# Local attention over 64 tokens: new tiling, rotation from PSUM and written-out units

## The chip, the cores and the metric

The kernel runs on one core of a Trainium2 chip. The metric is the device time of one execution in microseconds. Three executions of the kernel before took 5803.2, 5806.18 and 5810.18 us; their median is 5806.18.

## What is computed

A stack of four stages over 4 sequences of 1024 tokens with 128 features: a latent attention, six layers of local attention with window 32 and 16 heads ("L0"), a recurrent block, and two layers of local attention with window 64 and 8 heads ("L1"). Each local layer is followed by a gated feed-forward block. This is the attention of L1, cut to what matters:

```python
h = shift_token(x)                       # second half of the features from the token before
q, k, v = split(h @ wqkv)                # 8 heads of 64
q = l2norm(q) * qs;  k = l2norm(k) * ksc
q = q * cos * scale + rotate_half(q) * sin * scale
k = k * cos / scale + rotate_half(k) * sin / scale
# blocks of 64 tokens: each looks at itself and at the block before
sim = einsum('bhwid,bhwjd->bhwij', bq * 8, bk)      # 64 queries x 128 keys
mask = (i < j) | (i > j + 64) | (j == -1)
attn = softmax(where(mask, -max, sim))
x = x + einsum('bhwij,bhwjd->bhwid', attn, bv) @ wo
```

## The kernel before

The residual stream lies in SBUF with features on the partitions (`xa`, `xb`, 128 x 4096). A local family is run by `windowed_family` in `build` (L2166): it copies the masks, clears the key and value buffers (L2187, L2188), scales the rotation tables on POOL, and then runs, per layer, the attention phase, a norm phase and a feed-forward phase, with a barrier between them. L0 goes to `Banded.phase` (L960), L1 to `Windowed.phase` (L497) with G = 1 and W = 64.

In `Windowed.phase` a unit is one tile of 128 tokens with all 8 heads; a layer of L1 has 32 units. Each engine runs its own queue of steps in a hardware loop over 4 sequences and 2 bodies of 4 units (L798 to L809, L829 to L842, L860 to L870, L887 to L894), some units ahead of or behind the loop's index, and semaphores order them. A unit goes through these steps:

- ScalarE stages the shifted tile (`act_stage`, L617 to L619). TensorE projects q and k (`pe_qk`, L537), ScalarE squares them (L626), VectorE sums the squares (L679). POOL clamps (L745), ScalarE makes a first guess of the inverse root with Ln and Exp (L631, L635), POOL refines it by one Newton step (L751 to L761).
- VectorE multiplies q and k by that inverse, from PSUM to SBUF (`dve_norm`, L686). Then VectorE rotates q (`dve_q`, L693, L695 twice, L707) and POOL rotates k (`pool_rotate`, the same lines of `cos_sin` and L773), all from SBUF.
- TensorE transposes both (L555), ScalarE copies q once and k in two halves (L642, L644, L645), the keys into a block layout in which the other head's rows are zero.
- The scores (`pe_scores`, L564 to L574) are full 128x128 products per pair of heads, own mask first, and over the first 64 queries' prior block again 128x64 products, with its own mask.
- VectorE takes maxima and subtracts (L715, L719), ScalarE takes Exp (L659), VectorE sums and inverts (L725, L728), POOL divides (L778). TensorE transposes the weights (L584), ScalarE copies them (L666). The value products (L597, L598) read the tile and a copy `vc` with the prior rows, which ScalarE makes (L653 to L655). ScalarE copies the output (L672), TensorE projects it (L605), VectorE adds it to the stream (L738).

All products are fp32, which TensorE runs as two passes, so each matmul other than a transpose has two records. The masks are bf16.

`Banded` handles L0 with 64 units a layer (128 tokens, 8 of 16 heads). Its units are written out in Python, each engine with its own order (L1287 to L1328). It rotates q and k on VectorE straight from PSUM (`dve_rope`, L1174, L1178), adds the two parts on POOL (L1244) and normalises there afterwards (L1250). Scores are 64x32 tiles (L1043) on masks of the same shape (L1030), values 64x64 tiles (L1080), and SyncE moves value rows between partitions by DMA (`sp_shift`, L1266 to L1268).

## Time and profile before

| what | value |
| --- | --- |
| median of three executions | 5806.18 us |
| the profiled execution | 5802.89 us |
| its span, first to last instruction | 5801.1 us |
| mean granted TensorE clock | 0.947 of full speed |
| busy: TensorE / VectorE / ScalarE / POOL | 88% / 67% / 62% / 53% |

All rows come from the one profiled execution, so parts and sums are compared with its 5802.89 us. The engines' shares are means over four stages with different limits; for a change in one stage they say little, and the stage has to be looked up by itself. In all views PE is TensorE's matmuls, PEld its weight loads, DVE VectorE, ACT ScalarE, SP SyncE; L with a number is a line of the kernel. Groups in a timeline are merged: one row can stand for several passes.

### The profile page before, as it was taken

The page shows a single profiled execution, that of the slowest core. Times are in us where ns is not written, and L with a number is a line of the kernel's source. Part 1 is how long each engine was busy: PE and PEld are TensorE (multiplying, and loading weights), DVE is VectorE, ACT ScalarE, POOL GpSimd, SP SyncE. Part 2 cuts the span into 40 slices and gives each one's busy share as a digit, 9 for nine tenths or more (in the row PEclk, how much of TensorE's full clock was granted, in tenths as well). Part 3 has the DMA queues.
Part 4 walks back from the last instruction along what each step waited for, and adds up shares of the span by engine and source line. Part 5 has one row for each costly group of instructions (what it writes and reads, how often), then busy time and mean ns, then how long its engine had stood idle before and what let it go on. Part 6 is the DMA issues. An engine that isn't in the chain of part 4 may idle for free. (4 is left out here: it accounts for less than half of the span.)

```text
span 5801.1 us, 199092 instructions
## 1 busy us (share of the span) xinstructions
PE 5121.4 (88%) x78922; PEld 3310.7 (57%) x78922; DVE 3881.1 (67%) x6073; ACT 3591.2 (62%) x8150; POOL 3063.2 (53%) x3879
## 2 busy tenths in 40 slices
PE   3888889988998899989998999889987778888888
PEld 1333466665666466646664666556664346654665
DVE  2777677755775577647773777467753558866884
ACT  2566667755776477647773777467752336654663
POOL 0000078845885488728881888368840026634661
PEclk7899999999999999999998999999998789999999
DMA  2101111111111011101110111111110010000000
GB/s 88 30 24 29 44 36 39 38 33 28 38 38 42 20 38 39 34 27 38 38 39 24 37 38 38 29 34 38 39 36 21 0 39 0 0 8 4 0 0 37
DMA packets 156323, 174.61 MB, mean 30 GB/s; under 512 B 47663, under 2 KB 117196, under 8 KB 153932
## 3 DMA queue, kind: packets, MB, share of 16 engines
q1 hardware_dynamic: 155468, 162.75, 10.3%
q8 instruction: 593, 9.72, 0.7%
q14 instruction: 262, 2.15, 0.1%
HBM read 45.00 MB, written 8.39 MB: 9 GB/s over the span
## 5 line engine op out<-in xcount | busy, mean ns | idle before, releaser
L1244 POOL TENSOR_TENSOR arena<-arena 128x1024 f32<-128x1024 f32 x384 | 905.2, 2357 | 622.7 <-DVE arena L1178 367.0
L1162 ACT ACTIVATE arena<-psum 64x256 f32<-64x256 f32 x1536 | 580.3, 378 | 402.9 <-PE psum L1080 389.6
L1002 PE MATMUL psum<-arena 128*128 128x512 f32 x1536 | 747.8, 610 | 77.2 <-ACT arena L1107 53.8
L1250 POOL TENSOR_TENSOR arena<-arena,att_rinv 128x1024 f32<-128x1024 f32 x384 | 730.8, 1903 | 30.0
L493 POOL TENSOR_TENSOR arena<-arena,att_scale_qk 128x352 f32<-128x352 f32 x80 | 71.2, 930 | 1229.1 <-PEq L2175 594.4
L1193 DVE TENSOR_REDUCE att_mx<-psum 128x8 f32<-128x512 f32 x384 | 265.6, 692 | 643.8 <-PE psum L1043 643.8
L1174 DVE TENSOR_TENSOR arena<-psum,arena 128x1024 f32<-128x1024 f32 x384 | 466.7, 1215 | 101.8 <-ACT arena L1113 101.8
L1178 DVE TENSOR_TENSOR arena<-psum,arena 128x512 f32<-128x512 f32 x768 | 491.1, 681 | 0.0
L1080 PEld LDWEIGHTS psum<-arena 64*64 64x64 f32 x24576 | 400.0, 136 | 157.6 <-issue 157.4
L342 PE MATMUL psum<-hn,ffn_w 128*114 (+3 forms) x972 | 452.5, 617 | 32.0 <-ACT L360 32.0
L1089 PE MATMUL psum<-arena 128*128 128x128 f32 x3072 | 456.8, 293 | 19.9 <-ACT arena L1162 19.9
L1709 DVE TENSOR_REDUCE arena<-psum 128x1 f32<-128x512 f32 (+3 forms) x768 | 380.3, 551 | 135.0 <-PE psum L1612 110.1
L1186 DVE TENSOR_REDUCE att_ssq<-arena 128x16 f32<-128x1024 f32 x384 | 464.1, 1209 | 0.0
L1080 PE MATMUL psum<-arena 64*64 64x32 f32 x24576 | 442.4, 221 | 10.3 <-issue 8.4
L1013 PE MATMUL psum<-ident,arena 128*128 128x128 f32 x3072 | 420.4, 280 | 25.4 <-POOL arena L1250 25.4
L1002 PEld LDWEIGHTS psum<-arena 128*128 128x128 f32 x1536 | 268.7, 195 | 282.6 <-issue 223.9
L1255 POOL TENSOR_TENSOR arena<-arena,att_rden 128x512 f32<-128x512 f32 x384 | 400.4, 1043 | 45.6 <-DVE att_rden L1207 45.6
L1685 ACT ACTIVATE arena<-psum 128x512 f32<-128x512 f32 (+3 forms) x768 | 323.1, 493 | 155.9 <-PE psum L1663 91.7
L1062 PE MATMUL psum<-arena 128*64 128x256 f32 x3072 | 419.4, 394 | 0.0
L1089 PEld LDWEIGHTS psum<-arena 128*128 128x128 f32 x3072 | 382.2, 195 | 55.4 <-ACT arena L1162 21.3
L1113 ACT ACTIVATE arena<-psum 128x1024 f32<-128x1024 f32 x384 | 386.4, 1006 | 15.0 <-PE psum L1002 15.0
L1145 ACT ACTIVATE arena<-psum 128x512 f32<-128x512 f32 x384 | 229.8, 599 | 259.1 <-PE psum L1052 257.1
(220 smaller groups left out, 11408.5 us busy)
## 6 DMA issues: line engine op xcount, KB each, us to landing
arena<-arena SPq DMA_DIRECT2D x768, 64.0 KB, 2.0
arena<-arena SPq DMA_DIRECT2D x1536, 32.0 KB, 2.2
arena<-parts SPq DMA_DIRECT2D x384, 32.0 KB
arena<-in_L_wqkv SPq DMA_DIRECT2D x7, 1536.0 KB, 7.3
xres<-xa SPq DMA_DIRECT2D x32, 256.0 KB, 2.3
parts<-arena SPq DMA_DIRECT2D x16, 384.0 KB, 2.9
arena<-in_L_wo SPq DMA_DIRECT2D x7, 512.0 KB, 7.1
arena<-in_rope_L SPq DMA_DIRECT2D x2, 1408.0 KB, 6.3
```

What stands on the lines that cost most here:

```text
L342: nc.tensor.matmul(bank[0:HC[c], c, :], s.w1[:, off[which] + HO[c]:off[which] + HO[c] + HC[c]], m.hn[:, at], start=True, stop=True, skip_g ...
L1002: mm = nc.tensor.matmul(ps[:, side, :], s.h[:, tile % NT, :], att.wqkv[:, at:at + GW], start=True, stop=True, skip_group_check=True)
L1013: mm = nc.tensor.transpose(bank[:, c * P:(c + 1) * P], s.qkr[:, n % 2, side, c * P:(c + 1) * P], m.ident[:, :])
L1062: mm = nc.tensor.matmul(ps[HD * p:HD * (p + 1), 2, b * GW // 2:(b + 1) * GW // 2], s.h[:, tile % NT, HD * b:HD * (b + 1)], att.wqkv[:, at: ...
L1080: mm = nc.tensor.matmul(ps[out, 5 + p, at:at + 32], v, s.et[rows, c, 32 * b:32 * (b + 1)], start=True, stop=True, skip_group_check=True)
L1089: mm = nc.tensor.matmul(p_wo, att.wo[:, 4 * split(n)[1] + c, :], s.ot[:, c, :], start=c == 0, stop=True, skip_group_check=True)
L1162: ins = nc.scalar.activation(dst, src, ACT.Copy)
L1174: nc.vector.tensor_tensor(s.cos[:, :, :].rearrange("p a (h d) -> p a h d", d=HD), src, tabs[:, :, 0, :].unsqueeze(2).to_broadcast([P, 2, G ...
L1178: ins = nc.vector.tensor_tensor(to[:, :, :, a * H2:(a + 1) * H2], src[:, :, :, (1 - a) * H2:(2 - a) * H2], tabs[:, :, 1, a * H2:(a + 1) * ...
L1186: nc.vector.reduce_sum(s.ssq[:, :], s.sq[:, :].rearrange("p (h d) -> p h d", d=HD), AX_X).then_inc(s.s_squares_summed, 1)
L1244: nc.gpsimd.tensor_tensor(flat(s.qkr[:, n % 2, :, :]), flat(s.cos[:, :, :]), flat(s.sin[:, :, :]), ALU.add).then_inc(s.s_rotated, 1)
L1250: nc.gpsimd.tensor_tensor(qk, qk, s.rinv[:, :].unsqueeze(2).to_broadcast([P, 2 * GH, HD]), ALU.mult).then_inc(s.s_normalised, 1)
```

## The change

`Windowed` is cut down to the tables and small buffers (`Tables`), its phase goes, and a new class `Paired` runs L1. It has the form of `Banded`, with G = 1:

- Rotation of q and k by VectorE straight from PSUM (`dve_rope`, three instructions as in L1174 and L1178), the addition and the normalisation by POOL (`pool_rotate`, `pool_normalise`, as L1244 and L1250).
- Scores in 64x64 tiles: rows by head parity, columns by query block. Four masks of 64x64 on 512 columns and 16 products on 128 columns, which take a block's own and prior keys in one product. The keys are copied by one instruction.
- Values as 16 products of 128x64 on 64 columns; odd blocks read the value tile, even blocks a shifted copy that SyncE makes with two DMAs a unit. ScalarE's two `vc` copies go.
- PSUM is laid out anew: values and value projection share bank 2, half of the transposed weights share bank 4 with the transposed keys.
- Units written out in Python in a new order; the staging of the last feature column only at a sequence's start.
- `dve_sums`, `dve_weight_sums`, `act_squares`, `act_guess`, `act_exp`, `pool_clamp`, `pool_newton` and `pool_divide` do what they did, with waits that begin at unit 0. The masks that are loaded shrink to three kinds of 128 columns.

```diff
-class Windowed:
+class Tables:
...
+class Paired:
+    U = 4
+    G = 1
+    NT = 3
+    W = 64
+    def __init__(self, m, att):
+        self.m, self.att = m, att
+        sb, sem = m.sb, m.sem
+        top = att.tables_end
+        self.kt, top = m.carve(top, [P, 2048])
+        self.vt, top = m.carve(top, [P, self.U, GW])
+        self.vs, top = m.carve(top, [P, 2, GW])
+        self.h, at = m.carve(0, [P, self.NT, P])
+        self.sq, at = m.carve(at, [P, 2 * GW])
+        self.cos, at = m.carve(at, [P, 2, GW])
+        self.sin, at = m.carve(at, [P, 2, GW])
+        self.qkr, at = m.carve(at, [P, 2, 2, GW])
+        self.qt, at = m.carve(at, [P, 4, P])
+        self.e, at = m.carve(at, [P, 2, GH, P])
+        self.et, at = m.carve(at, [P, GH, P])
+        self.ot, at = m.carve(at, [P, 4, P])
+        assert at <= SCRATCH
+        self.ssq, self.lnv, self.y0, self.t1, self.t2, self.t3, self.rinv = att.ssq, att.lnv, att.y0, att.t1, att.t2, att.t3, att.rinv
+        self.mx, self.den, self.rden = att.mx, att.den, att.rden
+        self.mask = att.mask_p[:, :, :].rearrange("p t d -> p (t d)")[:, 0:3 * P].rearrange("p (k t) -> p k t", k=3)
...
+        ps = m.psum
+        p_qk, p_v, p_qt, p_kt = ps[:, 0:2, :], ps[:, 2, :], ps[:, 3, :], ps[:, 4, :]
+        p_wo, p_ot = ps[:, 3, 0:P], ps[:, 2, :]
+        p_s = ps[:, 5:7, :].rearrange("p b (c t) -> p b c t", t=P)
...
+        def k_place(n, block):
+            b = (2 * n + block) % 4
+            return 512 * (b % 2) + 256 * (b // 2)
+        def pe_qk(pe, n):
+            done(pe, s.s_tile_staged, n)
+            done(pe, s.s_squared, n - 1)
+            done(pe, s.s_roped, n - 1)
+            for side in range(2):
+                at = side * GW
+                mm = nc.tensor.matmul(ps[:, side, :], s.h[:, n % NT, :], att.wqkv[:, at:at + GW], start=True, stop=True, skip_group_check=True)
+            mm.then_inc(s.s_projected, 1)
+        def pe_transpose(pe, n):
+            done(pe, s.s_normalised, n)
+            done(pe, s.s_q_copied, n - 1)
+            done(pe, s.s_k_copied, n - 1)
+            done(pe, s.s_output_added, n - 3)
+            done(pe, s.s_weights_copied, n - 2)
+            for side, bank in ((0, p_qt), (1, p_kt)):
+                for c in range(4):
+                    mm = nc.tensor.transpose(bank[:, c * P:(c + 1) * P], s.qkr[:, n % 2, side, c * P:(c + 1) * P], m.ident[:, :])
+            mm.then_inc(s.s_transposed, 1)
+        def pe_scores(pe, n):
+            done(pe, s.s_less_maxima, n - 1)
+            done(pe, s.s_q_copied, n)
+            done(pe, s.s_k_copied, n)
+            for i in range(2):
+                kind = 2 if i == 0 and n % TILES == 0 else i
+                for p in range(2):
+                    rows = slice(HD * p, HD * (p + 1))
+                    nc.tensor.matmul(ps[W * i:W * (i + 1), 5 + p, :], m.ident_bf[rows, rows], s.mask[rows, kind:kind + 1, :].to_broadcast([HD, 4, P]),
+                                     start=True, stop=True, skip_group_check=True)
+            for c in range(4):
+                for i in range(2):
+                    even, odd = (i, i - 1) if i == 0 else (i - 1, i)
+                    at, to = k_place(n, even), k_place(n, odd)
+                    step = to - at
+                    at += W * c
+                    for p in range(2):
+                        rows = slice(HD * p, HD * (p + 1))
+                        keys = s.kt[rows, at:at + 2 * step].rearrange("p (s x) -> p s x", s=2)[:, :, 0:W]
+                        mm = nc.tensor.matmul(ps[W * i:W * (i + 1), 5 + p, P * c:P * (c + 1)], s.qt[rows, c, W * i:W * (i + 1)], keys,
+                                              start=False, stop=True, skip_group_check=True)
+            mm.then_inc(s.s_scores, 1)
+        def pe_transpose_weights(pe, n):
+            done(pe, s.s_weights_divided, n)
+            done(pe, s.s_weights_copied, n - 1)
+            done(pe, s.s_k_copied, no_later(n + 1))
+            for h in range(GH):
+                mm = nc.tensor.transpose(ps[:, 4 if h < 4 else 7, P * (h % 4):P * (h % 4 + 1)], s.e[:, n % 2, h, :], m.ident[:, :])
+            mm.then_inc(s.s_weights_transposed, 1)
+        def pe_v(pe, n):
+            done(pe, s.s_v_copied, n - 1)
+            done(pe, s.s_output_copied, n - 3)
+            nc.tensor.matmul(p_v, s.h[:, n % NT, :], att.wqkv[:, 2 * GW:3 * GW], start=True, stop=True, skip_group_check=True).then_inc(s.s_v_projected, 1)
+        def pe_values(pe, n):
+            shifted(pe, n)
+            done(pe, s.s_weights_copied, n)
+            done(pe, s.s_v_copied, no_later(n + 2))
+            done(pe, s.s_output_copied, n - 1)
+            for c in range(4):
+                for i in range(2):
+                    for p in range(2):
+                        h = 2 * c + p
+                        v = s.vt[:, n % U, HD * h:HD * (h + 1)] if i else s.vs[:, n % 2, HD * h:HD * (h + 1)]
+                        mm = nc.tensor.matmul(ps[HD * p:HD * (p + 1), 2, P * c + W * i:P * c + W * (i + 1)], v, s.et[:, h, W * i:W * (i + 1)],
+                                              start=True, stop=True, skip_group_check=True)
+            mm.then_inc(s.s_values_weighted, 1)
+        def pe_project_out(pe, n):
+            done(pe, s.s_output_copied, n)
+            done(pe, s.s_q_copied, no_later(n + 2))
+            done(pe, s.s_output_added, n - 1)
+            for c in range(4):
+                mm = nc.tensor.matmul(p_wo, att.wo[:, c, :], s.ot[:, c, :], start=c == 0, stop=True, skip_group_check=True)
+            mm.then_inc(s.s_output_projected, 1)
+        def act_stage(act, n):
+            slot, t = n % NT, n % TILES
+            col = X0 + n * P
+            done(act, s.s_projected, n - NT)
+            done(act, s.s_v_projected, n - NT)
+            nc.scalar.activation(s.h[0:64, slot, :], m.xa[0:64, col:col + P], ACT.Copy)
+            if t:
+                nc.scalar.activation(s.h[64:P, slot, :], m.xa[64:P, col - 1:col + P - 1], ACT.Copy).then_inc(s.s_tile_staged, 1)
+            else:
+                nc.scalar.activation(s.h[64:P, slot, 1:P], m.xa[64:P, col:col + P - 1], ACT.Copy)
+                nc.scalar.activation(s.h[64:P, slot, 0:1], m.xa[64:P, col - 1:col], ACT.Copy, scale=att.keep[64:P, 0:1]).then_inc(s.s_tile_staged, 1)
...
+        def act_qk(act, n):
+            done(act, s.s_transposed, n)
+            done(act, s.s_scores, n - 1)
+            nc.scalar.activation(flat(s.qt[:, :, :]), p_qt, ACT.Copy).then_inc(s.s_q_copied, 1)
+            k = s.kt[:, 0:1024].rearrange("p (s i c t) -> p s i c t", s=2, i=2, c=4)
+            nc.scalar.activation(k[:, :, n % 2, :, :].rearrange("p s c t -> p c s t"), p_kt.rearrange("p (c s t) -> p c s t", c=4, s=2),
+                                 ACT.Copy).then_inc(s.s_k_copied, 1)
+        def act_weights(act, n):
+            done(act, s.s_weights_transposed, n)
+            done(act, s.s_values_weighted, n - 1)
+            nc.scalar.activation(flat(s.et[:, 0:4, :]), ps[:, 4, :], ACT.Copy)
+            nc.scalar.activation(flat(s.et[:, 4:8, :]), ps[:, 7, :], ACT.Copy).then_inc(s.s_weights_copied, 1)
+        def act_v(act, n):
+            done(act, s.s_v_projected, n)
+            done(act, s.s_values_weighted, n - U)
+            shifted(act, n - U + 1)
+            nc.scalar.activation(s.vt[:, n % U, :], p_v, ACT.Copy).then_inc(s.s_v_copied, 1)
+        def act_out(act, n):
+            done(act, s.s_values_weighted, n)
+            done(act, s.s_output_projected, n - 1)
+            nc.scalar.activation(flat(s.ot[:, :, :]), p_ot, ACT.Copy).then_inc(s.s_output_copied, 1)
+        def dve_rope(dve, n):
+            tile = n % TILES
+            done(dve, s.s_squared, n)
+            done(dve, s.s_rotated, n - 1)
+            src = p_qk.rearrange("p a (h d) -> p a h d", d=HD)
+            tabs = att.rope_l[:, :, tile:tile + 1, :].rearrange("p (a f) t d -> p a f (t d)", a=2)
+            nc.vector.tensor_tensor(s.cos[:, :, :].rearrange("p a (h d) -> p a h d", d=HD), src,
+                                    tabs[:, :, 0, :].unsqueeze(2).to_broadcast([P, 2, GH, HD]), ALU.mult).then_inc(s.s_cos, 1)
+            to = s.sin[:, :, :].rearrange("p a (h d) -> p a h d", d=HD)
+            for a in range(2):
+                ins = nc.vector.tensor_tensor(to[:, :, :, a * H2:(a + 1) * H2], src[:, :, :, (1 - a) * H2:(2 - a) * H2],
+                                              tabs[:, :, 1, a * H2:(a + 1) * H2].unsqueeze(2).to_broadcast([P, 2, GH, H2]), ALU.mult)
+            ins.then_inc(s.s_roped, 1)
...
+        def dve_maxima(dve, n):
+            done(dve, s.s_scores, n)
+            done(dve, s.s_less_maxima, n - 1)
+            mx = s.mx[:, :].rearrange("p (b c) -> p b c", b=2)
+            nc.vector.reduce_max(mx, p_s, AX_X).then_inc(s.s_maxima, 1)
+            done(dve, s.s_maxima, n)
+            done(dve, s.s_weights_transposed, n - 2)
+            to = s.e[:, n % 2, :, :].rearrange("p (c b) t -> p b c t", b=2)
+            nc.vector.tensor_tensor(to, p_s, mx.unsqueeze(3).to_broadcast([P, 2, 4, P]), ALU.subtract).then_inc(s.s_less_maxima, 1)
...
+        def sp_shift(sp, n):
+            done(sp, s.s_v_copied, n)
+            done(sp, s.s_values_weighted, n - 2)
+            sp.dma_start(s.vs[0:W, n % 2, :], s.vt[0:W, n % U, :]).then_inc(s.s_v_shifted[n % 2], 16)
+            sp.dma_start(s.vs[W:P, n % 2, :], s.vt[W:P, (n - 1) % U, :]).then_inc(s.s_v_shifted[n % 2], 16)
+            @block.tensor
+            def _(pe):
+                for i in range(-2, UNITS + 3):
+                    unit(pe_transpose, pe, i - 1)
+                    unit(pe_values, pe, i - 3)
+                    unit(pe_scores, pe, i - 1)
+                    unit(pe_v, pe, i)
+                    unit(pe_transpose_weights, pe, i - 2)
+                    unit(pe_project_out, pe, i - 3)
+                    unit(pe_qk, pe, i + 2)
+            @block.scalar
+            def _(act):
+                act.preload_act_table_set("natural_log_exp_and_others")
+                for i in range(-2, UNITS + 2):
+                    unit(act_stage, act, i + 2)
+                    unit(act_v, act, i)
+                    unit(act_weights, act, i - 2)
+                    unit(act_exp, act, i - 1)
+                    unit(act_squares, act, i + 2)
+                    unit(act_qk, act, i)
+                    unit(act_guess, act, i + 1)
+                    unit(act_out, act, i - 2)
+            @block.vector
+            def _(dve):
+                for i in range(-2, UNITS + 3):
+                    unit(dve_add, dve, i - 3)
+                    unit(dve_sums, dve, i + 1)
+                    unit(dve_weight_sums, dve, i - 1)
+                    unit(dve_rope, dve, i + 2)
+                    unit(dve_maxima, dve, i)
+            @block.gpsimd
+            def _(pool):
+                for i in range(UNITS + 2):
+                    unit(pool_normalise, pool, i - 1)
+                    unit(pool_rotate, pool, i)
+                    unit(pool_clamp, pool, i)
+                    unit(pool_divide, pool, i - 2)
+                    unit(pool_newton, pool, i)
...
-                        nc.vector.memset(att.kt[:, :, :, :, :], 0.0)
-                        nc.vector.memset(att.v[:, :, :, :], 0.0)
+                        nc.vector.memset(pair.kt[:, :], 0.0)
+                        nc.vector.memset(pair.vt[:, :, :], 0.0)
...
-                    att.phase(G, c["window"], sp_work=load_ffn)
+                    pair.phase(sp_work=load_ffn)
```

## Rows read from the trace of the kernel before

**Rows 1.** Source view: first and last instructions of the 64-token layers, L617 and L738.
```profile
L617 ACT ACT_TABLE_LOAD  x2: 1283/1283/1283, 4723.7 to 5247.3; - x2
...
L738 DVE TENSOR_TENSOR xb<-psum,xa x66: 280/280/292, 4766.9 to 5670.9; 128x128 f32 x64, 128x128 f32<-128x128 f32 x2
```

**Rows 2.** Windows: us, busy us (instructions) of each engine, granted clock, DMA.
```profile
4900.00:4996.20 96.20, 84.35 (x674) 59.19 (x673) 84.39 (x89) 63.22 (x129) 63.75 (x80) 1.00 0.00 0
2002.50:2122.50 120.00, 117.31 (x2676) 82.84 (x2675) 92.96 (x145) 93.08 (x226) 101.43 (x128) 1.00 0.15 38
```

**Rows 3.** Waits, 4900 to 4996.2: total us, times, longest.
```profile
ACT arena L626 <- PE psum L537: 23.0, 8, 2.9
...
DVE arena L686 <- POOL att_rinv L761: 8.5, 8, 1.1
```

**Rows 4.** Groups by line and form, 4900 to 4996.2: count, busy us, mean ns.
```profile
L695 DVE TENSOR_TENSOR arena<-arena 128x256 f32<-128x256 f32 x16 | 18.8, 1213 | 0.0
...
L778 POOL TENSOR_TENSOR arena<-arena,att_rden 128x1024 f32<-128x1024 f32 x8 | 15.2, 1896 | 0.0
...
L686 DVE TENSOR_TENSOR arena<-psum,att_rinv 128x1024 f32<-128x1024 f32 x8 | 9.8, 1225 | 8.5 <-POOL att_rinv L761 8.5
...
L707 DVE TENSOR_TENSOR arena<-arena 128x512 f32<-128x512 f32 x8 | 8.8, 1100 | 0.3
...
L693 DVE TENSOR_TENSOR arena<-arena 128x512 f32<-128x512 f32 x8 | 7.6, 945 | 1.6 <-DVE arena L686 1.6
```

**Rows 5.** Groups by line and form, 32-token stage, 2002.5 to 2122.5.
```profile
L1244 POOL TENSOR_TENSOR arena<-arena 128x1024 f32<-128x1024 f32 x16 | 37.7, 2359 | 11.0 <-issue 11.0
...
L1178 DVE TENSOR_TENSOR arena<-psum,arena 128x512 f32<-128x512 f32 x32 | 20.5, 681 | 0.0
...
L1174 DVE TENSOR_TENSOR arena<-psum,arena 128x1024 f32<-128x1024 f32 x16 | 19.4, 1215 | 0.0
```

**Rows 6.** The page's DMA issues: count, KB each, median us to landing.
```profile
arena<-arena SPq DMA_DIRECT2D x768, 64.0 KB, 2.0
```

**Rows 7.** Timeline, 4984.5 to 4998: start us, us, engine, line.
```profile
4984.51 1.06 ACT L666 ACTIVATE arena<-psum 128x512 f32<-128x512 f32 x2
...
4985.51 0.34 PE L597 MATMUL psum<-arena 128*64 128x64 f32 x4
...
4986.37 0.34 PE L598 MATMUL psum<-arena 128*64 128x64 f32 x4
...
4987.63 0.38 PE L564 MATMUL psum<-att_mask,ident_bf 128*128 128x512 bf16 x1 [0.92 <-ACT arena L645]
...
4991.37 1.98 PE L537 MATMUL psum<-arena 128*128 128x512 f32 x4
...
4993.19 1.05 PE L605 MATMUL psum<-arena 128*128 128x128 f32 x8
...
4993.40 1.03 ACT L626 ACTIVATE arena<-psum 128x1024 f32<-128x1024 f32 x1 [2.86 <-PE psum L537]
...
4994.09 1.04 PE L584 MATMUL psum<-ident,arena 128*128 128x128 f32 x8
```

**Rows 8.** Timeline of the 32-token stage, 1998.4 to 2018.
```profile
2000.95 0.85 PE L1043 MATMUL psum<-arena 64*32 64x64 f32 x64
...
2001.73 1.16 PE L1089 MATMUL psum<-arena 128*128 128x128 f32 x8
...
2004.27 1.13 PE L1080 MATMUL psum<-arena 64*64 64x32 f32 x64
...
2005.34 1.09 PE L1013 MATMUL psum<-ident,arena 128*128 128x128 f32 x8
```

**Rows 9.** Source view of L1102 and L1216, 3780 to 4400 (sixth 32-token layer).
```profile
L1102 ACT ACT_TABLE_LOAD  x1: 1283/1283/1283, 3785.7 to 3785.7; - x1
...
L1216 DVE TENSOR_TENSOR xb<-psum,xa x32: 280/280/292, 3821.3 to 4288.3; 128x128 f32<-128x128 f32 x32
```

**Rows 10.** Timeline of the filling, 4724 on.
```profile
4725.83 3.78 PE L537 MATMUL psum<-arena 128*128 128x512 f32 x4 [15.98 <-ACT arena L619]
```

More of the change, by code:

```diff
@@ L409, in __init__ @@
         self.tables_end = top
-        self.mask = sb("att_mask", [P, P], BF16)
         self.mask_p = sb("att_mask_prior", [P, ROPE_TILES, HD], BF16)
         self.keep = sb("att_keep", [P, ROPE_TILES])
-        self.h, at = m.carve(0, [P, U, P])
-        self.sq, at = m.carve(at, [P, 2 * GW])
         self.ssq = sb("att_ssq", [P, 2 * GH])
@@ L432, in __init__ @@
-        self.vc, top = m.carve(top, [P, 2, GH, HD])
         self.mx = sb("att_mx", [P, GH])
-        self.e, at = m.carve(at, [P, 2, GH, P])
-        self.et, at = m.carve(at, [P, GH, P])
         self.den = sb("att_den", [P, GH])
         self.rden = sb("att_rden", [P, GH])
-        self.ot, at = m.carve(at, [P, 4, P])
-        assert at <= SCRATCH
-        self.s_tile_staged = sem("att_tile_staged")
-        self.s_q_k_projected = sem("att_q_k_projected")
-        self.s_v_projected = sem("att_v_projected")
@@ L443, in __init__ @@
-        self.s_squared = sem("att_squared")
-        self.s_squares_summed = sem("att_squares_summed")
-        self.s_sums_clamped = sem("att_sums_clamped")
-        self.s_sums_ln = sem("att_sums_ln")
-        self.s_norm_guess = sem("att_norm_guess")
-        self.s_newton1 = sem("att_newton1")
-        self.s_newton2 = sem("att_newton2")
-        self.s_newton3 = sem("att_newton3")
-        self.s_norm_inverse = sem("att_norm_inverse")
-        self.s_q_k_normalised = sem("att_q_k_normalised")
@@ L453, in __init__ @@
-        self.s_q_cos = sem("att_q_cos")
-        self.s_q_sin = sem("att_q_sin")
-        self.s_q_rotated = sem("att_q_rotated")
-        self.s_k_cos = sem("att_k_cos")
-        self.s_k_sin = sem("att_k_sin")
-        self.s_k_rotated = sem("att_k_rotated")
-        self.s_q_k_transposed = sem("att_q_k_transposed")
-        self.s_q_copied = sem("att_q_copied")
-        self.s_k_copied = sem("att_k_copied")
-        self.s_v_copied = sem("att_v_copied")
-        self.s_scores = sem("att_scores")
@@ L474, in __init__ @@
-        self.s_output_projected = sem("att_output_projected")
-        self.s_output_added = sem("att_output_added")
         self.s_loaded = sem("att_loaded")
@@ L2031, in shape_constants @@
         W = c["window"]
-        lag = i[:, None] - i[None, :]
-        own = np.where((lag >= 0) & (lag <= W), 0, MASKED)
-        prior = np.full((P, ROPE_TILES, HD), OFF)
-        prior[0:W, :, 0:W] = np.where(i[:W, None] <= i[None, :W], 0, MASKED)[:, None, :]
-        prior[:, [0, TILES]] = OFF
+        prior = np.zeros((P, ROPE_TILES, HD))
         if W == 32:
@@ L2043, in shape_constants @@
             prior[0:32, [0, TILES], 32:64] = OFF
-            own = np.zeros((P, P))
-        out["masks_" + name] = np.concatenate([own, prior.reshape(P, -1)], 1).astype(f)
+        else:
+            k, q = i[None, :] % W, i[:, None] % W
+            after_query, before_window = np.where(k > q, MASKED, 0), np.where(k < q, MASKED, 0)
+            slot = i[None, :] // W
+            kinds = [np.where(slot == 0, after_query, before_window), np.where(slot == 1, after_query, before_window),
+                     np.where(slot == 0, after_query, OFF)]
+            prior.reshape(P, -1)[:, 0:3 * P] = np.concatenate(kinds, 1)
+        out["masks_" + name] = prior.reshape(P, -1).astype(f)
         half = np.arange(0, HD, 2, dtype=f)
@@ L2118, in build @@
         m = Machine(nc, ctx)
-        norm, ffn, att, mla, gru = Norm(m), Ffn(m), Windowed(m), Mla(m), Gru(m)
-        band = Banded(m, att)
+        norm, ffn, att, mla, gru = Norm(m), Ffn(m), Tables(m), Mla(m), Gru(m)
+        band, pair = Banded(m, att), Paired(m, att)
         loaded = ctx.enter_context(nc.semaphore("loaded"))
@@ L2150, in build @@
         m.phase_end()
-        masks = P + ROPE_TILES * HD
+        masks = ROPE_TILES * HD
         def family_arrays(pre):
@@ L2177, in _ @@
                 def _(act):
-                    nc.scalar.activation(att.mask[:, :], m.hn[:, 0:P], ACT.Copy)
-                    nc.scalar.activation(att.mask_p[:, :, :], m.hn[:, P:masks].rearrange("p (t d) -> p t d", d=HD), ACT.Copy)
+                    nc.scalar.activation(att.mask_p[:, :, :], m.hn[:, 0:masks].rearrange("p (t d) -> p t d", d=HD), ACT.Copy)
                 @block.vector
```

456 lines of the change are left out of this document (123 added, 333 removed).

## The prediction, made before the change was run

> **What bounds the kernel now.** The change touches only the attention over 64 tokens, so the first thing to read is where that stage lies. The source view of the first and the last step of a layer gives it [rows 1]: each layer begins with a table load (4723.7 and 5247.3 us) and ends with the last addition into the stream (5670.9 plus 0.3). The second layer's stage is 423.9 us long; the first is its twin, so about 848 us, 14.6% of the span, can change. Everything else is left out of the sum.
>
> Inside, the windows view [rows 2] shows one stretch of the steady stage: 96.20 us, in which the squares on ScalarE ran 8 times [rows 3], so one unit (128 tokens) takes 12.02 us. With 32 units a layer is 31 x 12.02 = 372.6 plus 51.3 us of filling and draining. Per unit VectorE is busy 84.39/8 = 10.55 us, TensorE 10.54, POOL 7.97, ScalarE 7.90, at a granted clock of 1.00 [rows 2]. Two engines are nearly full, and the page's totals can't say which decides. The waits can [rows 3]: VectorE waits once a unit, 1.1 us, for POOL's inverse norm (L761), and that inverse is computed from the sums VectorE itself made (L679). So the ring is VectorE: its queue of 10.55 us, plus the 1.1 us and small gaps in which the norm goes through POOL and ScalarE. TensorE has slack before it.
>
> Then the groups of that stretch [rows 4] say why VectorE is that full: L695, 256 columns from SBUF, takes 1213 ns, while the 32-token stage's L1178, 512 columns from PSUM, takes 681 [rows 5]. The query's rotation competes with POOL's.
>
> **The change, part by part.** It puts this stage into the form of the 32-token stage (Banded), whose rows thus price most steps.
>
> VectorE. Removed per unit: normalising (L686, 1.225), cosine (L693, 0.945), two halves of the sine (L695, 2 x 1.213), the addition (L707, 1.100), 5.70 us [rows 4]. Added: rotation straight from PSUM of q and k, as L1174 and L1178: 1.215 + 2 x 0.681 = 2.58 us [rows 5]. Maxima, subtraction, sums and addition stay. 10.55 - 5.70 + 2.58 = 7.43 us.
>
> POOL. The rotated key's steps go; what remains is the 32-token stage's queue (addition of cosine and sine, L1244, 2.36; normalising; division; five small steps), 101.43/16 = 6.34 us a unit, with a division of twice the size, half of L778's 1.90 more: 7.3 us, against 7.97 now [rows 2, 4, 5].
>
> ScalarE. Two copies of the value tile and its prior rows go, the two key copies become one, one of three staging steps goes except at a sequence's start. At 0.53 for each of the three copies (half of L666's pair [rows 7]) that is 7.90 less 1.6, 6.3 us; nobody waits on its total.
>
> SyncE. Two shifts of 128 KB take over moving the prior block's values. The 32-token stage's smaller ones land in 2.0 us [rows 6]; bounds here are 2 and 5 us (more than twice the bytes). The values use them more than one whole iteration of 8 us after the copy that starts them, so they cost 0 as long as they land within about 8 us. They queue only behind the four loads of the feed-forward weights, at the start.
>
> Removed at no gain: the hardware loop (its steps are inside the 12.02), the larger memsets before the family (VectorE's are covered there by POOL's table scaling), one mask copy. Written-out code means more instructions to fetch; the 32-token stage has 2676 matmul passes in 120 us [rows 2] and shows no gap from it, and this one, with 98 passes in 8 us, needs about half that rate: 0, with 1 us a layer as the other end.
>
> TensorE. From start to start of groups [rows 7, 8]: q/k projection 1.82 (4991.37 to 4993.19), value projection half, 0.91; eight passes of 128 columns 0.90 (4993.19 to 4994.09), which prices both sets of transposes and the output projection; the values, 32 passes at 128x64 with 64 columns, 4985.51 to 4986.37 plus one group's 0.12: 0.98, and 32 such passes remain. The scores are new: 3.74 now (4987.63 to 4991.37). After, four masks and 16 products in 64x64 tiles, 128 columns, two passes each. One pass streams 128/512 of 1.82/4, 0.114 us. If four tiles run side by side, eight passes each: 0.91, plus the masks at once, 0.21: 1.12. L1080, the nearest row in form (64x64, 32 columns), does 64 passes in 1.07 us, 67 ns per pass of a tile for 28 ns of streaming, so 39 ns of loading show: 8 x 0.039 more gives 1.4. If nothing ran side by side: 32 x 0.114 + 4 x 0.21 = 4.5. L1043 did its 64 passes in 0.78 us where one by one they would take 3.6, so I stand near the low end: **1.2 us**. Sum: 1.82 + 0.91 + 3 x 0.90 + 0.98 + 1.2 = 7.6 us.
>
> So VectorE 7.4, POOL 7.3, TensorE 7.6: no engine's total decides alone, and I look for the ring between them. TensorE's order is transposes T, values, scores S, v, transposed weights, output, q/k. S waits for the copies of q and k, which ScalarE makes after the squares of the q/k projection that ended just before T. From T's start: ScalarE sees the projection after 0.21 and squares for 1.03 [rows 7]; T's result is there at 1.1, so the copies follow the squares, 1.06 for two of 512 columns (L666); 0.15 for the signal back (an estimate, like the 0.21). S starts at 2.45, though T and the values need only 1.88: 0.57 us of idle TensorE. Then 1.2 + 0.91 + 0.90 + 0.90 + 1.82 = 5.73 to the next T. **Period 8.18 us.** The others fit in it: rotation runs from 1.3 to 3.8, when the scores are there; POOL has 0.9 to spare; the weights' transposes start at 4.6 and POOL's division must be done then, which it is if POOL is early by its slack. What was the norm's wait is now off VectorE's path, since rotation no longer waits for it; what is late next is ScalarE's copy of q and k.
>
> Tile sizes change three times a unit (128x64, 64x64, back). In the 32-token stage L1080's 64 passes, with the change back to full size behind them, take 1.07 us in all before L1013 starts [rows 8], and no idle time is recorded there, so I put at most 0.1 on a change, and my 1.2 leaves room for it. What a full drain at each change would give is rival 5.
>
> **The sum.** Filling: the 32-token stage, whose unit passes through some four iterations, adds its first result 35.6 us after the layer's start [rows 9], 4 x 7.5 plus rest. Of the rest of 5.6, 3.0 is the distance inside an iteration from the q/k projection (0.9 after L1013) to the output projection L1089, 7.5 after the one shown [rows 8]. Here a unit spans five iterations (q/k at i+2, addition at i-3), and the output projection stands 0.9 ahead of q/k. So a layer is (31 + 5) x period + 5.6 - 3.0 - 0.9, plus 0.3 for the last addition: 2.0 us, with ends of 0 and 6. At 8.18: 296.5 us against 423.9, 127.4 less, 254.8 for two. The profiled execution took 5802.9 us (span 5801.1), 3.3 below the median of the runs, within their 0.1%. 5802.9 - 254.8 = **5548 us**.
>
> **The rivals.** (1) The queues don't mesh. Divide, Newton steps and normalisation stand in one POOL queue, and each waits for another engine. In the 32-token stage POOL idles 7.50 - 6.34 = 1.16 us a unit, 0.69 of it before L1244 (11.0/16) [rows 2, 5]. 7.3 + 1.16 and one more wait of 0.5 is about 9.0: layer 326.0, total 5607. For: three engines within 4% of each other. Against: the rings through POOL have 0.5 to 0.9 us of room. (2) The 64x64 tiles don't run side by side, so the change doesn't do what its shapes suggest: S 4.5, period 11.48, layer 415.3, total 5786. L1043 speaks against. (3) Slower: TensorE is granted its lower level. The filling of this stage shows it: L537's four passes take 3.78 us there [rows 10] and 1.98 in the steady stage [rows 7], 1.2 against 2.4 GHz. The tiles make TensorE's work smaller and leave an idle gap before S. At the low level the 5.73 doubles and T's end moves S to 3.15: 14.6 us, layer 527.6, total 6010. It decides once the mean granted clock is below about 0.62, where 2.45 + 5.73/clock passes 11.72, the period at which 36 periods + 2.0 equal 423.9. Against it: 1.00 granted in steady 32-token stage [rows 2] with the same kinds of tile. (4) S at its floor and the copies of q and k faster than priced: below 7.8, then VectorE and POOL hold it at about 7.6: 5506. (5) Each change of tile size empties TensorE before the next group starts. A group's end lies 0.16 us behind its successor's start (L537's row ends at 4993.35, L605 starts at 4993.19 [rows 7]); three times that makes the period 8.66, the total 5583. Against it: L1080's 1.07 us includes a change. The Trainium skill (TensorEngine Tiling (Array Packing), Key Properties) says that changing the tiling mode drains TensorE, and so speaks for this rival.
>
> **How the numbers follow.** The forecast (7.8 to 8.75, 5521 to 5589) gets 0.55, rival 1 0.23, rival 2 0.06, rival 3 0.03, rival 4 0.06, rival 5 0.07. A measurement here tells about 0.2%, 12 us, from no change. Faster: all but rival 3 and a third of rival 2, 0.95; same 0.02; slower 0.03. The range reaches from 5515 (period 7.7) to 5630 (9.3, the upper part of rival 1), leaving out about 2 in 10: rival 2, rival 3 and the ends.
>
> **What would show it.** Right: squares on ScalarE every 8.2 us; TensorE idle 0.4 to 0.7 a unit ahead of the score masks, released by the copy of the keys; scores in 1.1 to 1.4 us; rotation 1.2 and 0.68; no wait of VectorE for POOL's inverse; layers near 297 us. Wrong: a wait for POOL's normalisation ahead of T, or for the division ahead of the weights' transposes, of more than 0.5 us (rival 1); matmuls of the scores starting over 60 ns apart (rival 2); 0.1 us and more between the last value product and the first mask with all waits done (rival 5); granted clock under 0.9 in the stage (rival 3); the values waiting for the shifts.

## The result and the profile after

The changed kernel takes 5533.2 us (median of 4 runs, 5530.2 to 5535.3) against 5804.7 us before it on the same chips: a ratio of 0.9534, 95% interval 0.9517 to 0.955. The forecast was 5548 us, the range 5515 to 5630.

The source view shows where the stage now lies: its two layers begin with the table load of L1248, and the last addition is that of L1170.

```profile
L1248 ACT ACT_TABLE_LOAD  x2: 1283/1283/1283, 4729.1 to 5114.3; - x2
```

```profile
L1170 DVE TENSOR_TENSOR xb<-psum,xa x64: 278/292/293, 4770.7 to 5398.7; 128x128 f32<-128x128 f32 x64
```

The second layer runs from 5114.3 to 5398.7 + 0.3, 284.7 us against 423.9 [rows 1]; the first, from 4729.1 to its last addition at 5013.0, took 284.2 against 424.8. Together that is 279.8 us less, more than the 272.7 between the two spans (5801.1 and 5528.4). The other 7.1 us lie in stages that the change doesn't touch: the stage begins 5.4 us later than before, and in the experiments below, with the same code ahead of it, it begins anywhere from 4718 to 4745 us. Comparisons of a few microseconds are therefore made by layer length and period, not by the total.

A windows view of 80 us of the steady stage (columns: stretch, its length, busy us and instructions of PE, PEld, DVE, ACT, POOL, granted clock, DMA):

```profile
5245.00:5325.00 80.00, 77.72 (x982) 57.43 (x981) 76.00 (x91) 60.52 (x122) 71.85 (x81) 1.00 0.15 35
```

It answers to [rows 2]. The squares on ScalarE start every 8.01 us, so this is 9.99 units: TensorE is busy 7.78 us a unit, VectorE 7.61, POOL 7.19, ScalarE 6.06, at the full granted clock. All three heavy engines are about 90% full or more, and again the totals don't say which one decides. The waits of the same stretch (who <- for whom: total us, times, longest):

```profile
ACT arena L1115 <- PE psum L1033: 11.6, 10, 1.2
...
ACT arena L1078 <- PE psum L980: 4.5, 10, 0.4
POOL arena L1209 <- DVE att_rden L1165: 4.0, 10, 0.4
...
DVE xb L1170 <- PE psum L1056: 3.1, 10, 0.3
...
PE psum L1005 <- ACT arena L1096: 2.3, 10, 0.2
```

VectorE's wait for POOL's inverse [rows 3] is gone; what VectorE waits for now is the output projection, 0.3 us a unit. Nobody waits for POOL. TensorE waits once a unit, ahead of L1005, the score masks, and for L1096, ScalarE's copy of k. TensorE's own timeline gives the lengths of its steps (start us, us, engine, line):

```profile
5262.15 1.04 PE L992 MATMUL psum<-ident,arena 128*128 128x128 f32 x8
5263.11 1.15 PE L1046 MATMUL psum<-arena 128*64 128x64 f32 x32
5264.49 0.41 PE L1005 MATMUL psum<-att_mask_prior,ident_bf 64*64 64x512 bf16 x4 [0.23 <-ACT arena L1096]
5264.71 1.07 PE L1016 MATMUL psum<-arena 64*64 64x128 f32 x32
5265.71 1.12 PE L1033 MATMUL psum<-arena 128*128 128x512 f32 x2
5266.67 1.04 PE L1026 MATMUL psum<-ident,arena 128*128 128x128 f32 x8
5267.54 1.06 PE L1056 MATMUL psum<-arena 128*128 128x128 f32 x8
5268.44 1.88 PE L980 MATMUL psum<-arena 128*128 128x512 f32 x4
5270.15 1.04 PE L992 MATMUL psum<-ident,arena 128*128 128x128 f32 x8
```

From start to start: transposes 0.96, values and the wait behind them 1.38, masks and scores 1.22, value projection 0.96, transposed weights 0.87, output 0.90, q/k projection 1.71; together 8.00. ScalarE in the unit that follows:

```profile
5270.35 1.02 ACT L1078 ACTIVATE arena<-psum 128x1024 f32<-128x1024 f32 x1 [0.45 <-PE psum L980]
5271.27 0.59 ACT L1094 ACTIVATE arena<-psum 128x512 f32<-128x512 f32 x1
5271.75 0.60 ACT L1096 ACTIVATE arena<-psum 128x512 f32<-128x512 f32 x1
```

The projection of 5268.44 is followed by the transposes at 5270.15; 0.20 later the squares start, then the two copies back to back, which end at 5272.35. The same step one unit before let the masks start 2.34 us after the transposes. The new forms cost what their models did: VectorE's rotation as in [rows 5], and the score passes run side by side, each recorded at 0.27 us and 32 of them done in 1.0.

```profile
L1136 DVE TENSOR_TENSOR arena<-psum,arena 128x512 f32<-128x512 f32 x20 | 12.8, 680 | 0.0
...
L1132 DVE TENSOR_TENSOR arena<-psum,arena 128x1024 f32<-128x1024 f32 x10 | 12.2, 1224 | 0.0
...
L1016 PE MATMUL psum<-arena 64*64 64x128 f32 x320 | 10.7, 269 | 0.0
```

### The profile page after: what moved, and what is told of

Read it like the earlier page. It is cut to its first block and busy times, and to the rows that moved or that the text cites. A ratio compares the mean times of both kernels' runs of the same rounds, so it can differ in the third digit from the quotient of the medians.

```text
span 5528.4 us, 198470 instructions
## 1 busy us (share of the span) xinstructions
PE 4928.1 (89%) x79698; PEld 3197.8 (58%) x79698; DVE 3654.9 (66%) x5907; ACT 3446.4 (62%) x7842; POOL 2985.0 (54%) x3701
## 5 line engine op out<-in xcount | busy, mean ns | idle before, releaser
L626 PE MATMUL psum<-arena 64*64 64x32 f32 x24576 | 441.9, 221 | 10.6 <-issue 9.6
```

The source lines that it names most:

```text
L626: mm = nc.tensor.matmul(ps[out, 5 + p, at:at + 32], v, s.et[rows, c, 32 * b:32 * (b + 1)], start=True, stop=True, skip_group_check=True)
```

## The experiments

Two theories were to be told apart. The ring: TensorE's q/k projection, ScalarE's squares, its copies of q and k, and then the rest of TensorE's steps set the period of 8.01. Its rivals: VectorE's queue (7.6 of 8.0 us full) or POOL's sets it, and TensorE's wait is only what is left over. All periods are spacings of the squares in the middle of the second layer, between units of one sequence. The totals of the split and exchanged kernels are medians of 4 or 5 executions; those of the others, and of the two variants of the kernel before, are single executions.

**Take work from VectorE, from POOL, from SyncE.** Three kernels, each without one thing.

```diff
-            nc.vector.reduce_max(mx, p_s, AX_X).then_inc(s.s_maxima, 1)
-            done(dve, s.s_maxima, n)
```

> The row maxima of the 64-token stage are left out (0 is subtracted instead), 1.25 us less for VectorE a unit. Ring theory: period stays 8.01, total within 6 us of 5533, apart from shorter filling. Rival, VectorE's queue sets the period: period 7.6, total 5504.

Measured: period 8.01, total 5525.2, layers 281.8 and 282.5 us. The windows view of the same stretch:

```profile
5245.00:5325.00 80.00, 77.69 (x984) 57.38 (x982) 63.64 (x81) 60.53 (x122) 72.03 (x80) 1.00 0.15 35
```

VectorE went from 76.00 to 63.64 us busy and TensorE did the same work in the same time. VectorE's queue does not set the period; only the filling and draining became 2 us shorter a layer.

```diff
-            done(pe, s.s_normalised, n)
+            done(pe, s.s_rotated, n)
...
-            done(pool, s.s_normalised, n - 1)
...
-                    unit(pool_normalise, pool, i - 1)
```

> POOL leaves out the normalisation of q and k in the 64-token stage, 1.9 us less for POOL a unit (the inverse norms are computed and not used). Ring theory: period stays 8.01; the filling gets shorter by about 2 us a layer; total 5529 us. Rival, POOL's queue sets the period: 7.6 or less, total 5500.

Measured: period 8.01, total 5540.3, layers 285.6 and 284.2.

```profile
5250.00:5330.00 80.00, 77.80 (x980) 57.52 (x980) 75.99 (x91) 60.70 (x123) 52.76 (x71) 1.00 0.15 35
```

POOL has 19 us less to do and nothing moved, not even the filling. That part of the expectation was wrong, and the total is 7 us above the changed kernel's because this run came to the stage at 4737 us.

```diff
-            shifted(pe, n)
...
-            shifted(act, n - U + 1)
...
-                    sp_shift(sp, n)
...
+                        nc.vector.memset(pair.vs[:, :, :], 0.0)
```

> The two DMAs a unit that shift values between partitions are left out, with the waits for them; even blocks read zeros in place of values. Theory (they land well before they are used and collide with nothing): period 8.01, total within 6 us of 5533. Rival, their traffic or their waits slow VectorE, POOL or the values: period 7.9 or less, total under 5525.

Measured: period 8.01, total 5533.7, layers 284.6 and 284.4. The DMAs cost nothing; in the changed kernel they land 2.3 us after issue in the median and 4.1 at most.

**Add work to TensorE.** Issue each score product twice.

```diff
+                        for _ in range(2):
                             mm = nc.tensor.matmul(ps[W * i:W * (i + 1), 5 + p, P * c:P * (c + 1)], ...
```

> Each of the 16 score products is issued twice (so the scores are doubled, which changes the output). Ring theory: all of the added 1.0 us (32 passes at 31 ns) is on the path: period 9.0, total 5603 us. Rival, VectorE's or POOL's queue sets the period and TensorE's 0.5 us of idle time takes up half of it: period 8.5, total 5567.

Measured: period 9.02, total 5587.3 (layers 315.9 and 315.6). TensorE's timeline:

```profile
5262.46 0.41 PE L1005 MATMUL psum<-att_mask_prior,ident_bf 64*64 64x512 bf16 x4 [0.23 <-ACT arena L1097]
5262.68 2.08 PE L1017 MATMUL psum<-arena 64*64 64x128 f32 x64
5264.68 1.13 PE L1034 MATMUL psum<-arena 128*128 128x512 f32 x2
...
5271.48 0.41 PE L1005 MATMUL psum<-att_mask_prior,ident_bf 64*64 64x512 bf16 x4 [0.23 <-ACT arena L1097]
```

The scores' passes take 2.00 us instead of 1.00, and the period grows by the same 1.01: none of it fell into an idle gap. The total misses the expectation by 16 us: the run came to the stage 5 us early, and I had counted 35 periods a layer where 31 intervals, with a shorter drain, give (315.8 - 284.5) x 2 = 62.6 us.

**Move TensorE's step that fills the wait.** Values ahead of the transposes.

```diff
+                    unit(pe_values, pe, i - 3)
                     unit(pe_transpose, pe, i - 1)
-                    unit(pe_values, pe, i - 3)
```

> TensorE makes the value products ahead of the transposes of q and k; nothing else changes. Ring theory: what filled the wait now stands in the ring: the scores start about 3.25 us after the q/k projection instead of 2.36, period 8.9, total 5595 us. Rivals, VectorE's or POOL's queue sets the period: below 8.3, total under 5555.

Measured: period 9.20, total 5607.1. The timeline of both engines:

```profile
5264.70 1.88 PE L980 MATMUL psum<-arena 128*128 128x512 f32 x4
...
5266.51 1.15 PE L1046 MATMUL psum<-arena 128*64 128x64 f32 x32
...
5266.61 1.02 ACT L1078 ACTIVATE arena<-psum 128x1024 f32<-128x1024 f32 x1 [0.45 <-PE psum L980]
...
5267.59 0.86 PEld L992 LDWEIGHTS psum<-ident,arena 128*128 128x128 f32 x8
...
5268.72 0.60 ACT L1094 ACTIVATE arena<-psum 128x512 f32<-128x512 f32 x1 [1.08 <-PE psum L992]
...
5269.95 0.41 PE L1005 MATMUL psum<-att_mask_prior,ident_bf 64*64 64x512 bf16 x4 [1.27 <-ACT arena L1096]
```

The squares (5266.61) now run beside the values and are long done when ScalarE takes the first copy at 5268.72, 1.13 us after the transposes began; from there to the masks it is 1.23. So 2.36 from transposes to scores, as in the changed kernel, but this time with the transposes alone in the way, and with the values' 1.08 ahead of them on the path. The expected 8.9 had priced the values at 0.98 and the transposes' result at 1.1. The period grew by 1.19, the values' 1.08 and 0.10 more, because the q/k projection now stands ahead of the 128x64 values and takes 1.81 (5264.70 to 5266.51) where it took 1.71.

In the changed kernel itself the first copy starts 1.12 us after the transposes, behind the squares, and the transposes' result must be there at almost the same time. So taking away one of the two waits should give nearly nothing, and both together something.

**Take away one wait, the other, and both.** The squares of q start on the first half of the projection (`done2` waits for a count of 2n + part, and the matmuls now signal once a side):

```diff
-            nc.scalar.activation(s.sq[:, :].rearrange("p (a c) -> p a c", a=2), p_qk, ACT.Square).then_inc(s.s_squared, 1)
+            nc.scalar.activation(s.sq[:, 0:GW], ps[:, 0, :], ACT.Square)
+            done2(act, s.s_projected, n, 2)
+            nc.scalar.activation(s.sq[:, GW:2 * GW], ps[:, 1, :], ACT.Square).then_inc(s.s_squared, 1)
```

> Only the squares are split. Ring theory: the squares end 0.25 us earlier, but the copy of q must still wait for all eight transposes at about 1.1 us, so the scores start only 0.05 us earlier: period 7.96, total 5529 us. Rival, the squares alone are what the copies wait for: period 7.75, total 5515.

Measured: period 7.96 to 7.97, layers 284.0 and 282.8, total 5527.1. Here the copy of q (L1100) starts 1.07 us after the transposes (L996):

```profile
5268.19 0.60 ACT L1082 ACTIVATE arena<-psum 128x512 f32<-128x512 f32 x1 [0.24 <-DVE att_ssq L1150]
5268.20 1.04 PE L996 MATMUL psum<-ident,arena 128*128 128x128 f32 x8
5268.69 0.59 ACT L1084 ACTIVATE arena<-psum 128x512 f32<-128x512 f32 x1
...
5269.27 0.60 ACT L1100 ACTIVATE arena<-psum 128x512 f32<-128x512 f32 x1
```

That is 0.05 earlier than the 1.12 of the changed kernel, and all of the gain. The second half of the squares starts 0.10 before the row of the first ends, as in the other back-to-back pairs of ScalarE shown above; the copy starts only 0.01 before the squares' row ends, so it is the transposes that it still waited for, and their result is there 1.07 us after their start.

The copy of q starts on q's four transposes:

```diff
-            done(act, s.s_transposed, n)
+            done2(act, s.s_transposed, n, 1)
...
+            done2(act, s.s_transposed, n, 2)
             k = s.kt[:, 0:1024].rearrange(...)
```

> Only the signal of the transposes is split. Ring theory: the copy of q stands behind the squares, which end 1.1 us after the transposes' start, as before: period 8.01, total 5533 us. Rival, the copies wait for the transposes alone: period 7.8, total 5518.

Measured: period 8.01, layers 285.3 and 285.1. The total of 5527.7 is lower than the changed kernel's though its layers are not shorter.

Both splits together:

> Squares of q start when q's half of the projection is there, and the copy of q when q's four transposes are there; the work is the same. Ring theory (TensorE waits for squares, then copies, and its steps then make the period of 8.01 us): the scores start about 2.08 us after the transposes instead of 2.36, period 7.73, total 5513 us. Rival, VectorE's full queue sets the period (7.7 us of work in 8.01): period 7.95 or more, total within 5 us of 5533.

Measured: period 7.87, layers 278.5 and 279.4, total 5521.8, ratio to the kernel before 0.9502 (0.9486 to 0.9517). 0.05 and 0.00 alone, 0.14 together: the two waits stand side by side, as the ring has it. But 0.14 is half of the 0.28 expected. The waits of that kernel name what took their place:

```profile
DVE xb L1177 <- PE psum L1060: 3.1, 10, 0.3
...
ACT arena L1082 <- DVE att_ssq L1151: 2.4, 10, 0.2
```

The early squares now wait for VectorE's sums (L1151), which must have read the one buffer of squares; the kernel with only the squares split waits for them too, by 0.24 us, but there the transposes' result is the later one anyway. And those sums stand in VectorE's queue behind its addition, which itself waits for TensorE.

**Take that wait away too.** The sums ahead of the addition, on top of both splits, and by themselves:

```diff
+                    unit(dve_sums, dve, i + 1)
                     unit(dve_add, dve, i - 3)
-                    unit(dve_sums, dve, i + 1)
```

> e1_both_split with VectorE's sums of squares ahead of its addition. There the split squares still waited 0.24 us for VectorE to have read the one buffer of squares, and VectorE waited 0.31 a unit for the output projection. Ring theory: squares end 0.3 us earlier, the scores start 1.95 us after the transposes, where TensorE's own steps are the limit; TensorE's steps and VectorE's (7.6) are then both full: period 7.6 to 7.7, total 5500 to 5508 us. Rival, the squares wait for something else: period 7.87, total 5520.

Measured: period 7.71, layers 275.7 and 274.7, total 5505.9 (5 runs), ratio to the kernel before 0.949 (0.9477 to 0.9503). Windows and TensorE's timeline:

```profile
5240.00:5320.00 80.00, 80.00 (x997) 58.82 (x996) 76.66 (x94) 64.82 (x136) 74.84 (x82) 1.00 0.15 35
```

```profile
5265.51 1.04 PE L996 MATMUL psum<-ident,arena 128*128 128x128 f32 x8
5266.47 1.15 PE L1050 MATMUL psum<-arena 128*64 128x64 f32 x32
5267.56 0.41 PE L1009 MATMUL psum<-att_mask_prior,ident_bf 64*64 64x512 bf16 x4
```

TensorE is busy for all of the 80 us. The scores start 2.05 us after the transposes (1.95 was expected), which is what TensorE's own two steps take: 0.96 and 1.09. The ring through ScalarE is gone, and TensorE is the bound.

The exchange by itself:

> The changed kernel with only that exchange in VectorE's order. Ring theory: squares wait for the projection there, and VectorE's wait is slack: period 8.01, total 5527 to 5536 us. Rival, VectorE's wait of 0.31 for the output projection is on the path: period 7.7, total 5512.

Measured: period 8.01, layers 285.2 and 283.9, total 5525.8. Alone the exchange is worth nothing. On the same chip the two splits with it are 20 us faster than it alone; the period's 0.30 over 31 intervals and two layers gives 19.

**Where the gain came from.** The kernel before with one of its two causes eased at a time.

```diff
+                H, D = (GH, H2) if side else (1, 1)
-                ins = eng.tensor_tensor(halves(sin_b[:, :])[:, :, a, :], ...
+                ins = eng.tensor_tensor(halves(sin_b[:, :])[:, 0:H, a, 0:D], ...
```

> The kernel before, with the two halves of q's sine on VectorE cut from 256 columns to 1: 2.2 us less for VectorE a unit. Theory (VectorE's queue sets the old period of 12.02, TensorE with 10.5 us of work stands close behind it): the period falls to 10.6 to 10.9 and no further, total 5720 to 5735 us. Rival, the whole gain of 4.0 us came from VectorE alone: period 9.8, total 5665.

Measured: period 10.98, total 5754.6, layers 390.4 and 389.1 against 424.8 and 423.9. The total missed the expectation, also because this run came to the stage at 4744.5 us, 21 us later than the kernel before. And the edit removed less than I had priced: the source view (ns min/median/max) shows that the one-column operation can still take as long as the whole had.

```profile
L696 DVE TENSOR_TENSOR arena<-arena x136: 146/153/1226, 4756.5 to 5611.6; 128x1 f32<-128x1 f32 x136
```

```profile
5467.18 1.72 POOL L693 TENSOR_TENSOR arena<-arena 128x512 f32<-128x512 f32 x1
...
5467.70 1.29 DVE L696 TENSOR_TENSOR arena<-arena 128x1 f32<-128x1 f32 x2
...
5468.87 1.85 POOL L696 TENSOR_TENSOR arena<-arena 128x256 f32<-128x256 f32 x2
```

Over the steady stretch the pair took 0.68 us each (10.3 us for 16 in 87.8 us), so 2 x (1.213 - 0.683) = 1.06 us had been removed, and the period fell by 1.04. VectorE's time was on the old path one for one. Whether TensorE would have stopped the fall at 10.6, this run doesn't show.

```diff
-                    nc.tensor.matmul(place, s.qt[:, pair, 0:W], s.kt[:, (k - G) % U, pair, :, P - W:P], start=True, ...
-                    mm = nc.tensor.matmul(place, m.ident_bf[:, 0:W], s.mask_p[:, tile_of(j, k), 0:W].to_broadcast([P, 2, W]), ...
```

> The kernel before without the score products and masks of the prior block (L573, L574), about 1.2 us less for TensorE a unit. Theory (VectorE's queue sets the old period): period stays 12.02, total within 8 us of 5805. Rival, TensorE's steps are in the old ring: period 10.8 to 11.5, total 5730 to 5775.

Measured: period 12.02, total 5806.8, layers 421.4 and 421.6. The windows view, to be read against [rows 2]:

```profile
4900.00:4996.20 96.20, 72.97 (x578) 51.08 (x577) 84.39 (x89) 63.26 (x128) 63.75 (x81) 1.00 0.00 0
```

TensorE has 11.4 us less to do in these 8 units, 1.4 each, and the period stays; filling and draining became 2 to 3 us shorter a layer. So shorter scores alone don't move the old period, and less work for VectorE does. How far it then falls hangs on TensorE's scores: with the old 3.74 us in place of 1.22, the steps of the new ring would add up to 10.5. That number is a sum and not a run; the run with doubled scores supports it, as there 1.00 us more of scoring lengthened the period by 1.01.

## Why the prediction was right, and where its terms were off

- **Old bound.** VectorE's queue: shown by the last two experiments. That TensorE stood close behind, and would have stopped the fall at about 10.6, was not reached by any run and stays open. Part of what filled VectorE's queue may itself have been a wait for POOL, as the last section tells.
- **New bound.** The ring through the squares and copies was named ahead, and the runs that add, move and take away work agree with it. Its terms against the trace: transposes to scores 2.45 predicted, 2.34 measured; scores 1.2 and 1.22; value projection 0.91 and 0.96; transposed weights 0.90 and 0.87; output 0.90 and 0.90; q/k 1.82 (read behind a 128x64 group) and 1.71. Sum 8.18 and 8.00. Of the 0.18, 0.11 is the squares: the copies follow 0.92 us after the squares' start, and 1.03 had been put down.
- **The wait inside it** was mis-sized: 0.57 us of idle TensorE predicted, about 0.3 there (2.34 less 0.96 and 1.08), which is below the 0.4 to 0.7 that the prediction named as its own sign. The squares' 0.11 is one part; the others are the values, 1.08 and not 0.98, and the transposes, 0.96 and not 0.90. The last two only fill the wait, so they changed nothing in the period, but they left less to win by the splits.
- **What waits.** "The copies follow the squares" was half of it. The prediction had the squares end 1.24 us after the transposes' start and the transposes' result there at 1.1. The runs show 1.12 and 1.07, too close to tell the two apart by removing one: that gave 0.05 and 0.00, and both together 0.14.
- **Engines' totals.** TensorE 7.6 predicted; its steps alone take 7.71 in the last split kernel, where nothing holds them up. VectorE 7.43 predicted, 7.61 measured; POOL 7.3 and 7.19; ScalarE 6.3 and 6.06. Of the costs put at nothing, the shifts have a run of their own; written-out code leaves no gap in the rows shown; the setup was not tested, and lies within the scatter of the stage's start.
- **Filling.** 36 periods + 2.0 gives 290.4 us at the true period; the layers took 284.5. The first addition came 42.2 us after the second layer's start, near the five periods. The draining was too dear: the last four intervals between additions are 7.0, 7.0, 8.4 and 3.6 us, 6.0 less than four periods. By then the projections and rotations of later units have run out; that this is the cause was not tested. This term of 5.9 us a layer and the period's 0.17 made the stage 25 us cheaper than the sum, and 7 us in the other stages, which the sum had left alone, hid a part of it. Both errors inside the stage have the same sign, the layers' 284.5 lie well under the 297 that the prediction named, and the forecast came within 18 us of the profiled execution (5548 against 5530.2) partly by the luck of that scatter.
- **Rivals.** POOL's queue (1): 19 us of its 72 taken away changed nothing. Tiles one after another (2): 32 passes in 1.0 us. The low clock (3): 1.00 in the steady stage. The lower level was granted only while a layer fills, in the first projections and once more about 30 us into it, and while it drains (the windows at the end of this section). The floor (4): scores and copies took what they were priced at, 1.22 and 1.07, so the period never came under 7.8 by itself; when the splits brought it to 7.71, TensorE and not VectorE or POOL held it. Drains (5): eight transposes take 0.87 us ahead of a group of the same size and 0.96 ahead of the 128x64 values, and a side's projection takes 0.96 behind the 64x64 scores where it takes half of 1.71 elsewhere. So a change of tile size costs about 0.1 us here, not a full 0.16, and it lies within the forecast. The Trainium skill (TensorEngine Tiling (Array Packing), Key Properties) says that a change of the tiling mode drains TensorE; these rows agree with a drain, and with a small one.

The lower level of the clock, in windows over the filling and the draining (0.83 and 0.67 are the granted clock):

```profile
4755.00:4765.00 10.00, 7.51 (x62) 4.85 (x64) 7.96 (x10) 6.24 (x13) 8.24 (x10) 0.83 0.04 8
5390.00:5400.00 10.00, 6.59 (x56) 6.04 (x56) 0.58 (x2) 1.68 (x3) 1.36 (x1) 0.67 0.00 0
```

## What to carry over

When three engines are 90% full, don't ask which is fullest: write down, for one unit, who waits for whom around the loop, and test it by taking work away from the engines you acquit. Where two waits end at the same time, removing either one shows next to nothing, so try both together before dropping the idea. A buffer that is read late by another engine can be what an earlier start runs into next.

## What the runs showed of the hardware

An operation of VectorE with two inputs in SBUF was held until POOL's running operation ended. In the timeline of POOL and VectorE above, VectorE's one-column product starts at 5467.70, and POOL's L693 ends at 5468.90; VectorE's pair ends at 5468.99, and the next of POOL's starts at 5468.87. Such an operation alone takes 0.15 us and here took up to 1.23. The kernel before has the same meeting with its full products:

```profile
4989.04 1.72 POOL L693 TENSOR_TENSOR arena<-arena 128x512 f32<-128x512 f32 x1
...
4989.55 2.35 DVE L695 TENSOR_TENSOR arena<-arena 128x256 f32<-128x256 f32 x2
```

VectorE's pair starts while POOL's L693 has 1.21 us to run (to 4990.76). So a good part of the 2.35 us can have been waiting, and what the change took off VectorE's queue was then in part a wait for POOL; no run separates the two.

The Trainium skill (SBUF — State Buffer, Who interferes with whom) states it: the pair of ports that the two engines share is an exclusive lock, a VectorE operation with two SBUF inputs contends for it with a GpSimd operation that reads SBUF, and one with at most one SBUF input, outside the modes that use both ports, does not. These rows agree on both. In the changed kernel the product from PSUM, which reads only one input from SBUF, starts while POOL divides and still takes 0.68 us for 512 columns, against 1.21 for 256 from SBUF:

```profile
5263.49 1.90 POOL L1209 TENSOR_TENSOR arena<-arena,att_rden 128x1024 f32<-128x1024 f32 x1 [0.41 <-DVE att_rden L1165]
...
5264.55 1.28 DVE L1136 TENSOR_TENSOR arena<-psum,arena 128x512 f32<-128x512 f32 x2
```
